# Attention values normalized by VectorE in turned blocks, tanh in the exponentials' table, layer 2's products in other rounds

## What was changed

In both layers the copy, the store, the two loads and the inversion by ScalarE go. VectorE turns the bank in 32x32 blocks, so that each head's denominator stands beside its numerators, takes reciprocals of 16 columns, multiplies, and turns the finished group back. The rows of the output weights are reordered on the host for it. The triangle is cleared after each third of a pair, not after the whole pair. Tanh uses the table of the exponentials, and its place moves ahead; so do the silu passes, and the output products go in another order. In layer 2 the fourth value product and the adapter's product stand ahead of the loop, and the other products in other rounds.

```diff
 # both layers, VectorE
+            def turn_values(quad):
+                dve.wait_ge(pv_done, quad + 1)
+                if quad >= 1:
+                    dve.wait_ge(pv_weighed, quad)
+                dve.transpose(turned[:, :, :].rearrange("p b n -> p (b n)"), ps[:, PV_BANK, :]).then_inc(pv_turned, 1)
+            def weigh(quad):
+                dve.wait_ge(pv_turned, quad + 1)
+                dve.reciprocal(inverse[:, :], turned[:, :, E]).then_inc(inverted, 1)
+                dve.wait_ge(inverted, quad + 1)
+                half_of = quad % 2 * E
+                dve.tensor_tensor(weighed[:, :, half_of:half_of + E], turned[:, :, 0:E],
+                                  inverse[:, :].unsqueeze(2).broadcast_to([P, NT * 4, E]), ALU.mult).then_inc(pv_weighed, 1)
+            def turn_back(g):
+                dve.wait_ge(pv_weighed, 2 * g + 2)
+                if g >= 1:
+                    dve.wait_ge(o_low, g)
+                dve.transpose(o[:, :], weighed[:, :, :].rearrange("p b n -> p (b n)")).then_inc(normed, 1)
             for n in range(-LEAD, NP):
                 for r in range(3):
+                    if r == 2 and turn_at(n) is not None:
+                        turn_values(turn_at(n))
                     if n + LEAD < NP:
                         maxima(n + LEAD, r)
                         if r == 2:
                             keep_maxima(n + LEAD)
+                    if r == 2 and turn_at(n) is not None:
+                        weigh(turn_at(n))
+                    if r == 0 and norm_at(n) is not None:
+                        turn_back(norm_at(n))
 # both layers, ScalarE: keep_parts() and invert() are gone
-            act.preload_act_table_set("natural_log_exp_and_others")
+            act.preload_act_table_set("exp_and_others")
 # both layers, SyncE: the stores of parts and the loads of den and num are gone
 # both layers, TensorE, values()
-                    pe.wait_ge(selected, 2 * quad + 2)
+                if j != 2:
+                    pe.wait_ge(selected, 3 * (2 * quad + 1) + r + 1)
                     if quad >= 1:
-                        pe.wait_ge(parts_kept, quad)
+                        pe.wait_ge(pv_turned, quad)
 # layer 0, TensorE: output products
-            for t, c in OUT_ORDER:
+            for t in range(NT):
+                for c in range(KC):
 # layer 0, ScalarE, beside the last expert tiles
+                if i >= LATE + 2:
+                    tanh(i - LATE - 2)
 # layer 0, VectorE, end
+                if i == LATE + 1:
+                    turn_values(NQ - 1)
+                    weigh(NQ - 1)
+                    turn_back(G - 1)
+                if i == LATE + 2:
+                    dve.wait_ge(o_high, G)
+                    dve.tensor_tensor(ol[:, G - 1, :], o[:, :], f32(oh[:, G - 1, :]), ALU.subtract).then_inc(o_low, 1)
+                    silu(0)
+            silu(1)
+            silu(2)
+            gate(0)
+            silu(3)
+            for t in range(1, NT):
+                gate(t)
 # layer 2
-    PAIR_USES = {0: ("v", 3), 1: ("q", 1), 2: ("k", 1), 4: ("z", 0), 6: ("d", 0), 7: ("q", 2), 8: ("k", 2), 10: ("d", 1),
-                 13: ("q", 3), 14: ("k", 3), 17: ("d", 2), 20: ("d", 3)}
+    OUT_BEFORE = [(0, 0), (0, 1)]
+    OUT_AFTER = [(0, 2), (1, 0), (1, 1), (1, 2), (0, 3), (1, 3)] + [(t, c) for t in (2, 3) for c in range(KC)]
+    PAIR_USES = {0: ("q", 1), 1: ("k", 1), 4: ("d", 0), 6: ("q", 2), 7: ("k", 2), 9: ("d", 1), 11: ("d", 2),
+                 12: ("q", 3), 13: ("k", 3), 16: ("d", 3)}
 # layer 2, TensorE, ahead of the loop and behind it
+            value_product(3)
+            pe.wait_ge(k_low, 1)
+            adapter_product()
...
+            for t, c in OUT_BEFORE:
+                out_product(t, c)
             for quad, j in values_at(NP):
                 values(quad, j)
...
+            for t, c in OUT_AFTER:
+                out_product(t, c)
 # layer 2, ScalarE, end
+            act.wait_ge(pv_done, NQ - 1)
             for t in range(NT):
                 act.activation(th[:, t // 2, t % 2, :], half[:, t, :], ACT.Tanh).then_inc(tanh_done, 1)
+            act.wait_ge(normed, G)
+            act.activation(oh[:, G - 1, :], o[:, :], ACT.Copy).then_inc(o_high, 1)
 # layer 2, VectorE, end: silu for the four tiles, and then
+            turn_values(NQ - 1)
+            weigh(NQ - 1)
+            turn_back(G - 1)
```

More of the change, by code:

```diff
@@ L252, in load, with gate_x @@
         sp.dma_start(self.w[:, :, :, :], self.ins["l2_wqk"][0]).then_inc(self.w_in, 16)
-def gate_x(core, dve, t, silu, mixed, chain, x_done):
-    chain(dve.tensor_tensor(silu, silu, mixed, ALU.mult))
+def gate_x(core, dve, t, silu, mixed, chain, x_done, scale=1.0):
+    chain(dve.scalar_tensor_tensor(out=silu, in0=silu, scalar=scale, in1=mixed, op0=ALU.mult, op1=ALU.mult))
     dve.tensor_tensor(core.x[:, t, :], core.x[:, t, :], silu, ALU.add).then_inc(x_done, 1)
@@ L341, in mix_and_experts @@
         maskr = st.sb("maskr", [P, 2, 2, P], F32R)
-        inverse = st.sb("inverse", [P, T])
+        turned = st.sb("turned", [P, NT * 4, 32])
+        weighed = st.sb("weighed", [P, NT * 4, 32])
+        inverse = st.sb("inverse", [P, NT * 4])
         o = st.sb("o", [P, T])
         oh, ol = st.sb("oh", [P, KC, T], F32R), st.sb("ol", [P, KC, T], F32R)
-        num, den, parts = st.sb("numerators", [P, T]), st.sb("denominators", [P, T]), st.sb("parts", [P, 2, T])
         minus = st.sb("minus", [P, 1])
@@ L374, in mix_and_experts @@
         cols_scored, exp_done, selected = st.sem("cols_scored"), st.sem("exp_done"), st.sem("selected")
[L375 to L378, removed]
+        pv_done, pv_turned, inverted, pv_weighed = (st.sem("pv_done"), st.sem("pv_turned"), st.sem("inverted"),
+                                                    st.sem("pv_weighed"))
+        normed, o_high, o_low = st.sem("normed"), st.sem("o_high"), st.sem("o_low")
         step, share_done = st.sem("step"), st.sem("share_done")
@@ L405, in values_at, with turn_at @@
             return [(quad, j) for j in (range(4) if quad == NQ - 1 else ((0, 1), (2, 3))[n % 2])]
-        def parts_at(n):
-            return (n - 4) // 2 if n % 2 == 0 and n >= 4 else None
+        def turn_at(n):
+            return (n - 3) // 2 if n % 2 and n >= 3 else None
         def norm_at(n):
-            return (n - 8) // 4 if n % 4 == 0 and n >= 8 else None
+            return (n - 6) // 4 if n % 4 == 2 and n >= 6 else None
         tile_of, after_query, queried = {}, {}, None
@@ L500, in _ @@
                     store_queries(q_product_at(n))
[L501 to L515, removed]
         @block.gpsimd
@@ L530, in add_tile, with select @@
                     pool.tensor_tensor(f[:, t, :], f[:, t, :], acted[:, i % 2, :], ALU.add).then_inc(summed, 1)
[L532 to L538, removed]
+            def select(m, r):
+                pool.wait_ge(exp_done, 3 * m + r + 1)
+                both = probs[:, m % PS, :, :]
+                if r == 1:
+                    for h in range(2):
+                        places = both[:, h, 512:1024].rearrange("p (b n) -> p b n", n=P)[:, 0:4:3, :]
                         last = pool.affine_select(places, places, [[0, 2], [1, P]], ALU.is_ge, 0.0, base=0,
                                                   channel_multiplier=-1)
+                else:
+                    places = both[:, :, 0:P] if r == 0 else both[:, :, 1024:1024 + P]
+                    last = pool.affine_select(places, places, [[0, 2], [1, P]], ALU.is_ge, 0.0, base=0,
+                                              channel_multiplier=-1)
                 last.then_inc(selected, 1)
             def norm(g):
[L544 to L547, removed]
                 pool.wait_ge(normed, g + 1)
@@ L569, in _ @@
                         low_piece(split_at(n))
-                    if r == 2 and n >= 0:
-                        select(n)
+                    if n >= 0:
+                        select(n, r)
             add_tile(LATE - 1)
-            norm(norm_at(NP))
             for i in range(LATE, NTILES):
@@ L706, in _ @@
             pe.wait_ge(biased_done, LATE)
-            for t, c in OUT_ORDER:
[L708 to L717, removed]
+            for t in range(NT):
+                for c in range(KC):
+                    if t == 0:
+                        wait_chunk(NE * KC + c)
+                        pe.wait_ge(o_low, c + 1)
+                    s = (NE * KC + c) % SLOTS
+                    last = product(pe, ps[:, OUT_BANKS[t], :], [(oh[:, c, t * P:(t + 1) * P], ol[:, c, t * P:(t + 1) * P])],
+                                   [(ew.high[:, s, :], ew.low[:, s, :])], start=(c == 0), stop=(c == KC - 1))
+                last.then_inc(out_done, 1)
         @block.scalar
@@ L762, in relu, with tanh @@
                     load_chunks((i + 7) // 2)
+            def tanh(t):
+                act.wait_ge(summed, NTILES - 2 * NT + t + 1)
```

(190 more changed lines are left out.)

112 lines of the change are left out of this document (34 added, 78 removed).

## The program it belongs to

```python
scores = jnp.einsum('bhqd,bkd->bhqk', q, k) * scale          # layer 2: 'bhqd,bhkd->bhqk'
scores = jnp.where(causal[None, None], scores, -jnp.inf)
probs = jax.nn.softmax(scores.astype(jnp.float32), axis=-1)
out = jnp.einsum('bhqk,bkd->bqhd', probs, v).reshape(B, T, C)
s = out @ wo
...
x = x + s * g                                                # g = silu(ffn(xn))
```

## Where the time went without the edit

| what | value |
|---|---|
| median of 3 runs | 1062.75 us (1058.94 to 1066.57) |
| profiled execution, its time and its span | 1063.44 us, 1061.6 us |
| spans of the 8 cores | 1051.9 to 1061.6 us |
| TensorE busy | 882.1 us (83%) |
| VectorE busy | 597.9 us (56%) |
| ScalarE busy | 456.4 us (43%) |
| GpSimd busy | 434.4 us (41%) |
| store of the copied values, each | 256.0 KB, 2.5 us to landing, 16 times |
| layer 0 | to about 246 us |
| layer 2 | about 780 to 995 us |

### Its profile

One profiled execution on the slowest core, in us unless ns is written; L12 is line 12 of the kernel. 1 busy time (PEld: TensorE's weight loads), 2 busy tenths in 40 slices (PEclk: granted clock), 3 DMA queues, 4 the chain that ended last, 5 costly groups with the idle time before them and its releaser, 6 DMA issues. The chain is left out here.

```text
span 1061.6 us, 13672 instructions; the slowest of 8 cores (1051.9 to 1061.6 us)
## 1 busy us (share of the span) xinstructions
PE 882.1 (83%) x4624; PEld 651.4 (61%) x4624; DVE 597.9 (56%) x1097; ACT 456.4 (43%) x941; POOL 434.4 (41%) x437
## 2 busy tenths in 40 slices
PE   4989978984788989899999999997846688776487
PEld 3866645664566768687777777775635455544257
DVE  4475545345638395867768494935462644541643
ACT  3244435552344544546464635453430333454132
POOL 1144545551565554654656464632021312243310
PEclk9899989996889999999999999998968988997765
DMA  6543433213272433243332323410047444531010
GB/s 136 165 131 106 125 101 120 90 50 99 74 135 73 100 74 94 54 107 71 90 89 75 88 69 88 88 52 0 1 109 219 132 128 153 165 109 42 20 26 10
DMA packets 50692, 97.00 MB, mean 91 GB/s; under 512 B 7552, under 2 KB 8320, under 8 KB 50528
## 3 DMA queue, kind: packets, MB, share of 16 engines
q1 hardware_dynamic: 45872, 83.30, 29.3%
q10 hardware_dynamic: 4752, 12.85, 4.7%
HBM read 82.03 MB, written 17.10 MB: 93 GB/s over the span
## 5 line engine op out<-in xcount | busy, mean ns | idle before, releaser
L2262 POOL TENSOR_TENSOR ret_wl<-mix_pieces,ret_wh 128x512 fp32r<-128x512 f32 x116 | 150.2, 1317 | 83.8 <-ACT ret_wh L2155 83.6
L2336 DVE SCALAR_TENSOR_TENSOR ret_dec<-ret_rows,mix_lw,ret_limit 128x128 f32<-128x128 f32 x128 | 101.8, 855 | 15.1 <-DMA ret_rows<-decay_rows 14.7
L94 PE MATMUL banks<-xnT_high,ret_wh 128*128 128x512 f32 x196 | 87.9, 448 | 5.9 <-DVE ret_wl L1752 4.1
L1548 DVE TENSOR_REDUCE l_mcol<-banks 128x2 fp32r<-128x1024 f32 (+1 forms) x64 | 50.1, 816 | 69.0 <-PE banks L1320 68.9
L2155 ACT ACTIVATE ret_wh<-mix_pieces 128x512 fp32r<-128x512 f32 x116 | 68.7, 623 | 44.1 <-PE banks L96 20.6
L96 PE MATMUL banks<-xnT_high,ret_wl 128*128 128x512 f32 x196 | 79.5, 406 | 0.0
L95 PE MATMUL banks<-xnT_low,ret_wh 128*128 128x512 f32 x196 | 79.5, 406 | 0.0
L94 PE MATMUL banks<-ret_wh,ret_yh 128*128 128x512 f32 x128 | 53.9, 421 | 25.3 <-DVE ret_yl L2371 25.3
L1450 ACT ACTIVATE l_probs<-banks 128x1024 f32<-128x1024 f32 (+1 forms) x48 | 42.0, 881 | 72.1 <-PE banks L1337 71.9
L2276 POOL TENSOR_TENSOR ret_qT<-ret_rope_a,ret_rope_b 128x512 f32<-128x512 f32 x32 | 42.6, 1331 | 70.1 <-DVE ret_rope_b L2352 54.6
L769 ACT ACTIVATE l_probs<-banks 128x1024 f32<-128x1024 f32 (+1 forms) x48 | 41.9, 879 | 62.6 <-PE banks L641 62.6
(11 more groups left out here) (348 smaller groups left out, 2301.5 us busy)
## 6 DMA issues: line engine op xcount, KB each, us to landing
mix_pieces<-in_l_gw SPq DMA_DIRECT2D x36, 256.0 KB
l_qp<-l_q SPq DMA_DIRECT2D x32, 256.0 KB, 3.6
mix_pieces<-in_l_q SPq DMA_DIRECT2D x32, 256.0 KB
mix_pieces<-in_l_wo SPq DMA_DIRECT2D x32, 256.0 KB
ret_rows<-decay_rows SPq DMA_DIRECT2D x32, 256.0 KB, 5.2
mix_we_raw<-in_l_we ACTq DMA_DIRECT2D x14, 512.0 KB, 5.1
l_q<-l_qh SPq DMA_DIRECT2D x16, 256.0 KB
l_head_parts<-l_parts SPq DMA_DIRECT2D x16, 256.0 KB, 2.5
```

The lines of the kernel that those rows point to most:

```text
L94: pe.matmul(out, lh, rh, start=(start and c == 0), stop=False)
L1548: last = dve.reduce_max(mcol[:, m % 2, i:2 * NT:NT], ps[:, b:b + 2, off:off + size], AX.X)
L2262: pool.tensor_tensor(low_part, w[:, i % RING, :], f32(high_part), ALU.subtract).then_inc(w_low, 1)
L2336: last = dve.scalar_tensor_tensor(out=dec[:, s % 2, h, :], in0=rows[:, s % ROWS, h, :], scalar=lw[:, t, c:c + 1], in1=limit[:, :], op0=ALU ...
```

## Measured

Faster: a run takes 3.9% less time than it did.

The kernel got faster: the ratio to the kernel before is 0.9612, 95% interval 0.9539 to 0.9684, which is 41 us of 1062.7. The median over four runs, 1038.7 us, holds two executions in which some cores ran at a lower granted clock (down to 0.77 and 0.86) and is not used; the others took 1017.7 to 1029.7 us. The forecast was 1035 us, 28 us less than before.

What follows compares the result with a forecast made beforehand. TensorE was taken as mostly busy in the head loops, with an end chain in both layers it cannot fill. 14 + 6 + 8 - 4 = 24 us off and about 4 more gave 1035 us, range 1019 to 1051.

Steps and rivals of the forecast that it cites:

- Layer 0's loop: Layer 0's head loop: no term of its own, only waits for copied values, counted in about 4 us more off.
- about 4 more: Extra us off, from waits for copied values in layer 0 and a less idle TensorE before layer 3.
- Layer 0's tail: End of layer 0: tanh beside last expert tiles, output by tile, only the last gate after the last product; 6 us off.
- Layer 2's tail: After layer 2's last values: VectorE normalizes in place of the trip through memory, output products fill the gap; 14 us off.
- Layer 2's start and loop: Value product 3 and adapter's product fill the stored-key wait, 3.9 us of copied-value waits go; 8 us off.
- VectorE's added work: Turns and weighings in both loops, about 15 us a layer, before or beside the maxima; 4 us given back in all.
- A less idle TensorE before layer 3: After layer 2: a gain sharing about 4 us off with layer 0's waits for copied values.
- The rival named in the forecast: Both loops: VectorE's passes fall wholly into the maxima's chain, 30 us against 28 gained; 1070 us; slower given 0.05.
- Its other half: Part of the rival: the moved products make the rounds uneven; no size of its own, within 1070 us.

## Review

### Why the forecast was right in direction and short by a third

The main cause of the 41 us is that attention values no longer go through memory on their way to normalization. With the turned blocks alone, and everything else as before, the kernel ran at 0.9722, about 30 of the 41 us; the other orders of products, tanh and silu, the clearing by thirds and the other rounds of layer 2 bring the rest together. By the ratio the new time is some 1021 us, near the lower end of the forecast's range of 1019 to 1051 us: its width held the time, and not its sum, which had next to nothing for the largest piece.

**Layer 0's loop was the step that failed.** The forecast gave it no term of its own, only a share of "about 4 more" for waits on the copies, against 4 us given back for VectorE in all. Measured, the loop fell by 17.1 us (149.8 to 132.7 on core 3). The page of before hides this: ScalarE is busy 43% and its inversion waits once only. But the next exponentials stand behind that inversion in ScalarE's program, and the 9.2 to 10.6 us in which it stood kept them, and then TensorE, waiting; TensorE stood 6.2 us on core 3 and went on at a granted clock of 0.61, then 0.82, before it was back at 1.00. With only those loads moved ahead of the stores that delayed them, layer 0 got 9.2 us shorter. Taking the whole way through memory out brought another 4.3 us of loop on core 3 (139.1 to 134.8), and the rest of the change, with the triangle cleared by thirds, 2.1 us.

**Layer 0's tail, 6 us forecast, measured 5.6** (35.7 to 30.1), but the credit was misplaced: the forecast named tanh beside the expert tiles and output tile by tile. The normalization alone, with tanh and the products as before, already gave 3.7 us, and the reordering 1.9. That the size came out is partly luck.

**Layer 2's tail, 14 us forecast.** The stretch behind the last values fell from 28.6 to 17.9 us, 10.7. The mechanism was the one named: the trip from the last values to the product of numerators and inverses took 10.3 us before on core 0; turning, reciprocal, weighting and turning back took 2.25 us on core 3, near the estimate of 2.5. What was mis-sized is when its result is ready: the values are split into a high and a low part, and the low part, which the last ten output products need, was put at 4.7 us behind the values and came at 6.8. The turning began 2.4 us late, behind four silu passes of 0.88 to 1.79 us beside GpSimd's clearing and bias work, and the pass for the low part took 1.45 us in place of 0.69. TensorE waited 3.92 us and went on at its lower clock level (granted 0.55), so that the ten products took 8.8 us where 7 were forecast. The step from the last exponentials to the last values, which the forecast did not count, fell besides, from 8.4 to 4.7 us, so the tail as a whole fell by 14.4. In it TensorE waited 2.27 us for GpSimd's clearing before and not at all after, and the values took 2.36 us in place of 3.70, at a granted clock of 1.00 in place of 0.66; what the clearing by thirds and what the two output products moved ahead of the values give of this, no run separates. So the 14 us forecast fit the whole tail only because a gain that it left out made up for this loss, which is luck.

**Layer 2's start and loop, 8 us forecast, 11.1 measured** (5.9 ahead of the first exponentials and 5.2 in the loop on core 3; 6.5 and 6.8 by the medians of the 8 cores). The fourth value product and the adapter's product did fill the wait for stored keys: 8.2 us before, 1.7 us in the first round after, on core 3. But other waits grew. These are TensorE's waits in layer 2 on core 3 for the stored keys, for the loads of the maxima and for the maxima themselves, before and after (total us, times, longest):

```profile
PE banks L1314 <- DMA l_kp<-l_k: 8.2, 1, 8.2
PE banks L1337 <- DMA l_qp<-l_mrow: 2.8, 2, 2.2
PE banks L1337 <- DVE l_mcol L1548: 1.4, 4, 0.4
```

```profile
PE banks L1321 <- DMA l_qp<-l_mrow: 9.8, 4, 3.8
PE banks L1321 <- DVE l_mcol L1540: 7.9, 10, 1.8
PE banks L1298 <- DMA l_kp<-l_k: 3.1, 2, 1.7
```

The maxima and their loads together cost TensorE 4.2 us before and 17.7 after, and 4.6 with only the turned blocks put in. On the 8 cores it is 2.1 to 5.4 us before and 14.0 to 18.7 after. Whether the moved products or VectorE's new order cause it, no run separates.

**VectorE's added work, 15 us a layer forecast, 4 us of it given back.** It measured 16.5 us in layer 0 on core 3, by these groups of instructions (busy us, mean ns, 60 to 224 us):

```profile
L831 DVE TENSOR_TENSOR l_weighed<-l_turned,l_inverse 128x256 f32<-128x256 f32 x8 | 6.0, 752 | 0.3
...
L823 DVE STREAM_TRANSPOSE l_turned<-banks 128x512 f32<-128x512 f32 x8 | 5.7, 708 | 2.0 <-PE banks L635 2.0
...
L838 DVE STREAM_TRANSPOSE l_o<-l_weighed 128x512 f32<-128x512 f32 x4 | 2.8, 700 | 0.0
...
L828 DVE RECIPROCAL l_inverse<-l_turned 128x16 f32<-128x16 f32 x8 | 2.0, 254 | 0.3
```

The size was right, and almost none of it lay on the path in layer 0: TensorE's wait for the maxima is 0.8 us before and after. In layer 2 this wait grew from 1.4 to 7.9 us with the whole change and was 1.7 us with only the turned blocks put in; so it comes with the layer's other changes, and not from the turned blocks by themselves.

**A less idle TensorE before layer 3** brought nothing: what follows layer 2 took 65.2 us before and 65.9 after.

The rival named in the forecast, that VectorE's passes fall wholly into the maxima's chain and the kernel takes 1070 us, needed the maxima to be TensorE's main wait; 0.8 us of it in layer 0 before already spoke against that. Its other half, rounds made uneven by the moved products, may stand behind the 17.7 us of waits in layer 2; that loop still got 5.2 us shorter.

### What to carry to other kernels

Look at the waits of every engine that works in order, not only at those of the busiest: one long wait of a half-idle engine delays all that stands behind it in its program, and the stage around it pays. When a trip through memory is costed, read from the queue's timeline when its transfers are issued, since a load placed behind a store inherits all that the store waits for. When work is moved ahead of a wait, check that it ends before the wait does; four passes that end 2.4 us late sit on the path again.

### What the runs showed of the hardware

The block transposes of 128x512 f32 cost hardly more than a plain pass: 0.704 to 0.718 us from the bank and 0.695 to 0.712 us from SBUF in all instances on core 3 of the whole change, against 0.69 us for an addition of that shape. The weighting, with both inputs in SBUF, spread far more:

```profile
L831 DVE TENSOR_TENSOR l_weighed<-l_turned,l_inverse x8: 424/533/1528, 96.8 to 203.8; 128x256 f32<-128x256 f32 x8
```

These are the least, median and greatest duration in ns. The Trainium skill, page "SBUF — State Buffer", section "Who interferes with whom", says that a VectorE instruction with two SBUF inputs contends with a GpSimd instruction that reads SBUF, and that one with a single SBUF input, outside the two-port modes, does not. The trace agrees in both halves. On core 3 the seven weightings with no GpSimd instruction beside them took 0.42 to 0.43 us, and the three that ran beside a GpSimd subtraction of 128x512 elements took 1.46 to 1.53; the silu passes of layer 2, all beside GpSimd, took 0.88 to 1.79 us. The transposes stay within 0.02 us, with a GpSimd instruction beside them for their whole length or without one.

The wait for the two loads of 256 KB that stalled ScalarE ended 8.2 us after the second was issued (134.81 to 143.02). In the same queue three stores of queries were issued just ahead of them, at 131.30 to 132.62, and two loads and a store behind them; the store of the copies, of the same size, landed in 2.2 us in the median on the same core. What of the 8.2 us is queueing and what the transfer, no run separates.
